# First pair in the order keys, tokens, values; a threshold search whose GpSimd work is released in quarters

## The edit

*Start.* The loads are issued in another order: wk, preg, preb, three tiles of x instead of two (`FIRST = 3`), ctxT of pair 0, ctxN of pair 0, then wv, wq, pair 1 and the rest. TensorE does pair 0's keys ahead of its values; the first half of the values stands ahead of the first scores and the second half behind them. The deviations of pair 0 no longer pass through DRAM: `first_rstd` multiplies each column of `c_rstd`, broadcast as weights, with the identity, and ScalarE copies the bank into `rstd_rows[0]`. The statistics of the other five tiles of x move from `xattn_first` into pair 0's step, between its maxima on VectorE and at the end of its step on GpSimd, and ScalarE's cast of pair 2 goes to the end of that step. The low part of wv moves from VectorE to GpSimd. The products on zeros are 10 and 8 instead of 18.

*Search.* `gate_hi` is gone, and all rounds count on `gate_row`. The counts keep their form; the first round counts 896 tokens when their gates are ready and the last 128 afterwards. In each round the `or` that makes `base` stands behind the verdict instead of behind `thr`. The copies into `gate` and the cast of w1 are done by ScalarE elsewhere. GpSimd's pieces (four of w1, the `info` steps, and w2 now in four) wait for `thr_set`, which VectorE raises as a count begins; the last waits for `eq_bf`. TensorE does products on zeros between votes and in the selection. The rows of expert 0 are transposed into two banks, cast and split by halves.

```diff
+            sp.dma_start(wk[:, :, :], t["wk"].rearrange("(c p) n -> p c n", p=P)).then_inc(wk_in, 16)
...
+            sp.dma_start(x[:, 0:FIRST, :], x_pairs[:, 0:FIRST, :]).then_inc(x0_in, 16)
+            sp.dma_start(ctxT[0][:, :, :], t["ctxT"][:, 0:512].rearrange("(c p) n -> p c n", p=P)).then_inc(ctxT_in[0], 16)
+            sp.dma_start(ctxN[0][:, :, :], t["ctx"][0:512, :].rearrange("(p k) d -> p k d", p=P)).then_inc(ctxN_in[0], 16)
+            for w, n, s in ((wv, "wv", wv_in), (wq, "wq", wq_in)):
+                sp.dma_start(w[:, :, :], t[n].rearrange("(c p) n -> p c n", p=P)).then_inc(s, 16)
+            load_pair(1, 1)
...
             def xattn_first():
                 pe.wait_ge(idle_set, 1)
-                keep_clock(18)
+                keep_clock(10)
                 pe.wait_ge(wk_in, WK_ALL)
                 key_weights()
+                keep_clock(8)
+                pe.wait_ge(wkl_set, 1)
+                pe.wait_ge(cl_set, 1)
+                key_project(0, 0, 0)
+                pe.wait_ge(const_set, 2)
+                zq_transpose(0)
+                key_project(0, 0, 1)
+                first_rstd()
+                pe.wait_ge(wq_in, 16)
+                query_project(0, False)
+
                 pe.wait_ge(wvl_set, 1)
-                pe.wait_ge(const_set, 2)
...
+            def first_rstd():
+
+                pe.wait_ge(rstd_set, 1)
+                for k in range(4):
+                    last = mm(PT[1][:, :].rearrange("p (n k) -> p k n", k=4)[:, k, :], c_rstd[0][:, k:k + 1].to_broadcast([P, P]), ident[:, :],
+                              start=True, stop=True)
+                last.then_inc(rows_mm, 1)

...
                 w = 1 - u
-                pe.wait_ge(k_set, 2 * n + 2)
+                pe.wait_ge(k_set, 2 * n + 1)
                 pe.wait_ge(q_set, n + 1)
                 scores(n, 0)
+                pe.wait_ge(k_set, 2 * n + 2)
+                if isinstance(n, int) and n == 0:
+                    keys_values(0, 0, 1)
                 if proj:
                     at_least(pe, wo_set, n - 1, 1)
                     zq_transpose(n + 1)
+                    if isinstance(n, int) and n == 0:
+                        pe.wait_ge(v_set, 2)
                     keys_values(n + 1, w, 0)
                     keys_values(n + 1, w, 1)
                 else:
...
+            keep_clock(2)
             for k in range(len(SHIFTS)):
-                pe.wait_ge(search_step, 3 * k + 2)
+                pe.wait_ge(enough_set, k + 1)
...
+                else:
+                    keep_clock(5 if k + 1 < len(SHIFTS) else 2)
             pe.wait_ge(route_step, ROUTE["lead"])
             mm(X[:, 0:E], ones_f[:, :], lead[:, :], start=True, stop=True).then_inc(lim_mm, 1)
...
+            keep_clock(1)
             pe.wait_ge(route_step, ROUTE["gt_bf"])
...
+            keep_clock(3)
             pe.wait_ge(route_step, ROUTE["sel_bf"])
             marked(R[1][:, 0:NT * E], sel_bf, True, True).then_inc(slot_mm, 1)
...
-            pe.wait_ge(apT_set, 2 * NT)
+            keep_clock(8)
             slots(0)
             keep_clock(6)
             slots(1)
...
             def xattn_step(n, u, load, proj, post, ahead, second):
                 row_max(n, 0)
                 row_max(n, 1)
+                if not post:
+                    dve.wait_ge(x_in, 16)
+                    query_stats(FIRST, PAIRS, 3)
                 row_max(n, 2)
                 row_max(n, 3)
...
+            def count(tokens, at, into):
+                return v.tensor_scalar(over[:, tokens], gate_row[:, tokens], at.bitcast(FP32), None, ALU.is_ge, ALU.add,
+                                       accum_out=into[:, :])
+
+
+            dve.wait_ge(gate_set, 1)
+            count(slice(0, (NT - 1) * P), offs[:, 0:1], cnt0).then_inc(counted, 1)
             for k, shift in enumerate(SHIFTS):
...
+                if k == 0:
+                    dve.wait_ge(gate_set, 2)
+                    link(count(slice((NT - 1) * P, NT * P), offs[:, 0:1], cnt), counted, 2)
+                    v.tensor_scalar(enough[:, :], cnt[:, :], cnt0[:, :], CAP - 0.5, ALU.add, ALU.is_ge).then_inc(enough_set, 1)
+                    before = offs[:, 1:2]
+                else:
+                    link(count(slice(0, NT * P), thr[:, :], cnt), counted, k + 2)
+                    v.tensor_scalar(enough[:, :], cnt[:, :], CAP - 0.5, None, ALU.is_ge).then_inc(enough_set, 1)
+
+                    link(v.tensor_tensor(base[k % 2][:, :], base[(k + 1) % 2][:, :], delta[:, :], ALU.bitwise_or), base_step, k)
+                    if k + 1 < len(SHIFTS):
+                        v.tensor_tensor(older[:, :], base[k % 2][:, :], offs[:, k + 1:k + 2], ALU.bitwise_or)
+                    before = older[:, :]
                 dve.wait_ge(votes_mm, k + 1)

...
+                    link(v.tensor_tensor(thr[:, :], before, delta[:, :], ALU.bitwise_or), thr_set, k + 1)
+            link(v.tensor_tensor(base[0][:, :], base[1][:, :], delta[:, :], ALU.bitwise_or), base_step, len(SHIFTS))
...
-            evac_exT(0)
+            for q, ready in enumerate((ex0h_set, exh_set)):
+                dve.wait_ge(ready, 1)
+                half = slice(q * P, (q + 1) * P)
+                last = v.tensor_tensor(exT_l[:, :, half], bank[5 + q][:, 0:D].rearrange("p (c n) -> p c n", c=DK),
+                                       exT_h[:, :, half].bitcast(FP32), ALU.subtract)
+            last.then_inc(exT_set, 1)
...
+            pool.wait_ge(h_set, NT)
+            w1_low(0, 0, (0, 1))
+            pool.wait_ge(thr_set, 1)
+            w1_low(0, 0, (2,))
+            pool.wait_ge(thr_set, 2)
+            w1_low(0, 0, (3,)).then_inc(w1la_set, 1)
+            pool.wait_ge(gate_col_set, 1)
...
+            pool.wait_ge(thr_set, 3)
+            part(g.tensor_copy(view[:, :, :, 2], gate[:, :, :]), 1)
...
+            pool.wait_ge(thr_set, 4)
+            part(g.tensor_copy(view[:, :, :, 3], g_rest[:, :, :]), 3)
...
             pool.wait_ge(w2h_set, 1)
-            g.tensor_tensor(w2_l[0][:, :, :], w2[0][:, :, :], w2_h[0][:, :, :].bitcast(FP32), ALU.subtract).then_inc(w2l_first, 1)
+            for k in range(3):
+                pool.wait_ge(thr_set, 5 + k)
+                w2_low_first(k)
+
+            pool.wait_ge(route_step, ROUTE["eq_bf"])
+            w2_low_first(3).then_inc(w2l_first, 1)
```

More of the change, by code:

```diff
@@ L247, in build @@
         gate_set, row_mm, wg_set, base_step = sem("gate_set"), sem("row_mm"), sem("wg_set"), sem("base_step")
-        search_step, votes_mm = sem("search_step"), sem("votes_mm")
+        counted, enough_set, votes_mm, delta_set, thr_set = (sem(n) for n in (
+            "counted", "enough_set", "votes_mm", "delta_set", "thr_set"))
+        ex0_mm, ex0h_set = sem("ex0_mm"), sem("ex0h_set")
         route_step, lim_mm, tie_mm, slot_mm, info_set = sem("route_step"), sem("lim_mm"), sem("tie_mm"), sem("slot_mm"), sem("info_set")
@@ L308, in spread_rstd @@
                 at_least(sp, k_set, 2 * m - 2)
-                sp.wait_ge(rstd_sent, 16 * m + 16)
+                alone(sp)
+                sp.wait_ge(rstd_sent, 16 * m)
                 alone(sp)
@@ L725, in ex_transpose, with first_transpose @@
                 last.then_inc(exT_mm, 1)
+            def first_transpose():
+                for q, (to, done) in enumerate(((bank[5], ex0_mm), (bank[6], exT_mm))):
+                    pe.wait_ge(ex_in[0][q], 16)
+                    for c in range(DK):
+                        last = tr(to[:, c * P:(c + 1) * P], ex[0][q][:, c * P:(c + 1) * P], ident[:, :])
+                    last.then_inc(done, 1)
             def up(e, u):
@@ L883, in xattn_first @@
                 evac_q(0)
+                query(1)
+                ctx_stats(1, 1, 1)
             def xattn_step(n, u, load, proj, post, ahead, second):
@@ L902, in xattn_step @@
                 if proj:
-                    if not post:
+                    if isinstance(n, int) and n == 1:
                         dve.wait_ge(x_rr_set, 2)
@@ L1060, in _ @@
                 link(v.tensor_scalar(delta[:, :], X[:, 0:1], step, -float(1 << shift), ALU.mult, ALU.add),
[L1061 removed]
+                     delta_set, k + 1)
                 if k + 1 < len(SHIFTS):
[L1063 to L1071 removed]
+                    link(v.tensor_tensor(thr[:, :], before, delta[:, :], ALU.bitwise_or), thr_set, k + 1)
+            link(v.tensor_tensor(base[0][:, :], base[1][:, :], delta[:, :], ALU.bitwise_or), base_step, len(SHIFTS))
             least = base[0][:, :].bitcast(FP32)
@@ L1239, in xattn_first @@
                 evac_k(0, 1)
+                evac_v(0, 0, 0)
+                evac_v(0, 0, 1)
             def xattn_step(n, u, load, proj, post, ahead, second):
-                if ahead:
+                if ahead and post:
                     ctx_high(n + 2, u, load + 1 - u)
@@ L1266, in xattn_step @@
                     evac_k(n + 1, 1)
+                if ahead and not post:
+                    ctx_high(n + 2, u, load + 1 - u)
```

(12 more changed lines are left out.)

133 lines of the change are left out of this document (51 added, 82 removed).

## The program it belongs to

```python
def _L0_xattn_ref(Q, K, V, ...):          # Q = layernorm(x), K = V = ctx
    Qn = _layernorm(Q, pre_g, pre_b)
    Kn = _layernorm(K, pre_g, pre_b)
    q, k, v = Qn @ Wq, Kn @ Wk, V @ Wv    # 8 heads of 32
    A = softmax(clip(q k^T / 16, -1e4, 1e4))
    O = _layernorm(A v, ln_g, ln_b)
    return O + gelu(O @ Wo)
...
def _L0_ffn_ref(x, Wg, W1, b1, W2, b2):   # 8 experts, 1024 tokens, k = 256
    S = sigmoid(xt @ Wg).T
    G, I = top_k(S, k)                    # each expert takes its 256 best tokens
    ex = xt[I]
    hid = gelu(ex @ W1 + b1)
    out = (hid @ W2 + b2) * G
    new_x = zeros.at[I].add(out)
```

## The kernel as it stood

| | us |
|---|---|
| median of 3 runs | 378.85 |
| lowest, highest | 376.16, 379.56 |
| the profiled execution | 377.86 |
| its span in the trace | 375.7 |
| TensorE busy | 317.5 (85%) |
| VectorE busy | 270.5 (72%) |
| ScalarE busy | 220.4 (59%) |
| GpSimd busy | 174.7 (47%) |

### Profiler output for the unedited kernel

How to read it: one execution, slowest core, us unless ns; L and a number is a source line. 1 busy time by engine, 2 the same in 40 slices (tenths; PEclk the granted TensorE clock), 3 DMA queues, 4 the chain that set the end, 5 groups by cost and what they waited for, 6 DMA issues and landing times.

```text
span 375.7 us, 8421 instructions
## 1 busy us (share of the span) xinstructions
PE 317.5 (85%) x2858; PEld 266.8 (71%) x2867; DVE 270.5 (72%) x740; ACT 220.4 (59%) x435; POOL 174.7 (47%) x202
## 2 busy tenths in 40 slices
PE   5687999999999988899999984005799999999992
PEld 2676878888788865566667653003699999999992
DVE  3653778787787887889899755985577787686730
ACT  3054774775867857473544466300298889888760
POOL 1248664263372373444444300831528665866433
PEclk9688999999999999999999997555799999999998
DMA  7753065350410104910000010000638668766222
GB/s 246 235 164 113 3 141 163 125 139 3 140 28 0 30 2 133 333 42 22 23 28 28 29 39 33 0 0 1 180 130 232 169 203 282 215 171 211 33 30 28
DMA packets 27310, 38.74 MB, mean 103 GB/s; under 512 B 3728, under 2 KB 20624, under 8 KB 27280
## 3 DMA queue, kind: packets, MB, share of 16 engines
q1 hardware_dynamic: 24208, 34.15, 29.2%
q0 software_dynamic: 3072, 4.20, 5.9%
HBM read 34.12 MB, written 4.21 MB: 102 GB/s over the span
## 4 chain that ended last, share of the span: by engine, by line
PE 63%; DVE 14%; DMA 6%; ACT 5%; issue 4%; POOL 3%; SPq 2%; POOLq 1%; DVEq 0%; ACTq 0%
PE bank L750 4%; PE bank L735 4%; PE bank L751 4%; PE bank L752 4%; PE bank L578 4%; PE bank L737 4%; PE bank L736 4%; DMA shared<-in_ctxT 3%; PE bank L561 3%; PE bank L471 3%; DVE over L1052 3%; PE bank L483 3%; PE bank L460 3%; PE bank L437 2%; PE bank L397 2%
## 5 line engine op out<-in xcount | busy, mean ns | idle before, releaser
L1596 POOL DMA_INDIRECT out<-y,tok_out x16 | 29.6, 1850 | 39.6 <-ACT y L1373 37.5
L1121 DVE TENSOR_TENSOR hid_l<-bank,hid_h 128x512 fp32r<-128x512 f32 x32 | 22.1, 692 | 26.7 <-ACT bank L1395 26.7
L750 PE MATMUL bank<-w_h,hid_h 128*128 128x256 f32 x128 | 37.6, 294 | 0.3 <-DVE hid_l L1121 0.3
L735 PE MATMUL bank<-exT_h,w_h 128*128 128x256 f32 x128 | 37.4, 292 | 0.4 <-DVE exT_l L1114 0.4
L1394 ACT ACTIVATE hid_h<-bank,b 128x256 fp32r<-128x256 f32 x64 | 32.4, 506 | 8.4 <-PE bank L737 8.4
L736 PE MATMUL bank<-exT_l,w_h 128*128 128x256 f32 x128 | 36.7, 287 | 0.0
L737 PE MATMUL bank<-exT_h,w_l 128*128 128x256 f32 x128 | 36.7, 287 | 0.0
L751 PE MATMUL bank<-w_l,hid_h 128*128 128x256 f32 x128 | 36.2, 283 | 0.0
L752 PE MATMUL bank<-w_h,hid_l 128*128 128x256 f32 x128 | 36.1, 282 | 0.0
L1534 POOL TENSOR_TENSOR arena<-skT,head_rows 128x512 f32<-128x512 f32 x16 | 20.1, 1275 | 34.5 <-ACT sqT L1286 34.5
L1192 ACT ACTIVATE arena<-arena,nmx 128x256 f32<-128x256 f32 x64 | 29.1, 504 | 8.7 <-DVE nmx L845 8.5
(11 more groups left out here) (236 smaller groups left out, 969.3 us busy)
## 6 DMA issues: line engine op xcount, KB each, us to landing
shared<-in_w SPq DMA_DIRECT2D x16, 1024.0 KB, 8.8
shared<-in_ctx SPq DMA_DIRECT2D x8, 512.0 KB, 5.2
shared<-in_ctxT SPq DMA_DIRECT2D x8, 512.0 KB, 5.9
shared<-rstd_dram SPq DMA_DIRECT2D x8, 256.0 KB, 4.5
b<-in_b SPq DMA_DIRECT2D x8, 128.0 KB, 3.5
out<-x SPq DMA_DIRECT2D x8, 128.0 KB, 1.7
h_dram<-hh SPq DMA_DIRECT2D x8, 128.0 KB, 1.7
arena<-in_x SPq DMA_DIRECT2D x1, 768.0 KB, 9.4
```

What stands on the lines that cost most here:

```text
L735: mm(to, w1_h[u][:, c, cols], exT_h[:, c, :], start=(c == 0), stop=False)
L750: mm(to, hid_h[:, f, cols], w2_h[u][:, f, :], start=(f == 0), stop=False)
L1121: v.tensor_tensor(hid_l[:, fs, :], bank[k][:, :].rearrange("p (f n) -> p f n", f=2), hid_h[:, fs, :].bitcast(FP32), ALU.subtract).then_inc ...
L1596: g.indirect_dma_start(out[:, :], bass.IndirectOffsetOnAxis(ap=tok_out[u][q][:, :], axis=0), y[u][q][:, :], None, compute_op=ALU.add).then ...
```

## Measured

Run time went down by 3.3%.

The changed kernel takes **365.75 us** (median of 4, 364.99 to 366.00) against 378.92 (median of 4, 376.16 to 379.56) of the kernel before on the same chip: ratio 0.967, 95% interval 0.964 to 0.970, so 13.2 us faster. The prediction said 360.0 and 356 to 368. The profiled execution took 365.93, with a span of 364.2 and a mean granted clock of 0.983. Before it was 377.86, 375.7 and 0.928, so 11.5 us of span are to be accounted for.

The account below looks back on a forecast made before the run. TensorE was taken as full except in the start and in search and selection, where waits and VectorE sums hanging behind GpSimd cost time. Terms 10.3 + 7.1 + 0.5 + 0.8 = 18.7 us gave 360 us, range 356 to 368.

Parts of the forecast that it names:

- First scores, forecast 18 to 19: Sign in the start: pair 0's first scores come at 18 to 19 us (18.5 worked out) instead of 26.9.
- Start, term 10.3: Loads and order of the first pair: second pair's first maximum near 36 instead of 47.25; 10.3 us, from 7 to 11.5.
- The rule weighed there: Search: skill's rule that single-source f32 SBUF operations lock GpSimd out; by it `base` is held 1.2 us in six rounds.
- First verdict, 1.4: Search, first round: 896 columns counted early, 128 after the last sigmoid; verdict at 230.9 instead of 232.30, 1.4 us.
- Rounds, 5.7: Search: rounds of 2.15 us without hangs; seven rounds and 0.9 make 16.0 against 21.7, so 5.7 us.
- Halves, 0.5: Transposition of expert 0's rows by halves: first half is out before the second lands; 0.5 us, bounds 0.3 and 0.6.
- Zeros, 0.8: Products on zeros on TensorE: cover gaps and keep the clock up for expert 0; 0.8 us, from -2 to +1.8.
- The clock at 1.00 from round three to expert 0: Sign in search and selection: TensorE's clock stays at its upper level from the third round until expert 0.
- the third: Rival: loads of pairs 3 and 4 and pair 2's spread rows delay pair 2; half the start lost, 365; chance 0.1.
- The clock stayed up in the start: Negates a rival: TensorE's clock falls in start and search, gain 11.0 us, so 368; chance 0.15.
- GpSimd's pieces left `base` alone: Negates a rival in the search: pieces collide with `base` in six rounds, -0.6 to -7 us, midway 364; chance 0.1.
- the tokens landed in time: Negates a rival in the start: pair 0's tokens land late, slower than before if at 26 us or later; chance 0.02.

Follow-up runs that it names:

- that experiment: The changed kernel with pair 0's deviations spread through DRAM as before instead of by TensorE, keys still first: 370.58 us, ratio 0.981.
- both hangs gone: The changed kernel with pair 1's low part held until the second query is made, and pair 2's deviations ahead of its low part on GpSimd: 368.84 us.
- freeing the query alone: The changed kernel with GpSimd's low part of pair 1 held until VectorE has made the second query: 365.15 us, ratio 0.965.
- the last experiment: The changed kernel with twelve forms of VectorE operations measured behind its end, alone and beside a GpSimd subtraction; its time says nothing.
- the memsets: The changed kernel with 40 small memsets of an unused tile added to GpSimd's program before the self-attention: 363.20 us, ratio 0.960.
- One program: The changed kernel with pair 1's low part held back, the cast of pair 2's tokens in early halves, and the 40 memsets: 362.78 us, ratio 0.959.

## Looking back

### Why the prediction was right in its verdict and 5.8 us off

The terms below are read in the profiled executions, where 18.7 us were forecast and 11.5 measured, 7.2 too much. The medians are only 5.8 off, because the profiled execution of before happened to be 1.1 under its median and that of after 0.2 above. Of the misses above 0.2 us all go one way: 3.1 in the start, 0.4 in the first verdict, 2.2 at the gather, 1.0 from the gather to expert 0's first product, 0.7 from the products on zeros. The likeliest case, 357 to 363, missed; that 365.75 still lies in the range is owed to the width that the rivals gave it.

- **First scores, forecast 18 to 19:** 18.93. Loads, weights, key products, deviations (ready at 13.9, forecast 13.6) and spreading (1.05, forecast 0.9) were right. That the trip through DRAM can't stay once the keys are first is borne out by the 4.8 us of that experiment; that its removal alone would be worth nothing was not run.
- **Start, term 10.3, measured 7.2.** The step that failed is "it is the sums of two SBUF operands that wait for GpSimd's whole instruction". It priced the second query at 0.4, and the sum on pair 2's variances went in with the 7.6 us taken over from before; they took 1.54 and 1.49. The maxima came at 38.46 instead of 36.3. With both hangs gone they came at 37.13, so some 0.8 of the 2.2 is something else: TensorE's value products of pair 1 were to end at 24.4 and ended at 25.50, and VectorE waits for the key products behind them. That wait is also why freeing the query alone gained only 0.2 at the second pair, while freeing the sum gained 1.1. On the way to the sixth pair another 1.6 went (8.8 to 7.16), where the prediction had 0.6: the wait for pair 2's low part, 1.22 on TensorE, stood in no step, though the change puts ScalarE's cast, on which that low part waits, at the end of pair 0's step. Its share can't be told apart from that of the spread rows.
- **The rule weighed there.** The trace shows the count at 1.28 beside GpSimd and the query at 1.54 instead of 0.41. The Trainium skill (SBUF — State Buffer, Practical consequences) draws this very line: copies, casts and scalings of an SBUF source can enter the mode that takes the shared pair, the form that writes out its accumulator and the reductions can't. The trace agrees, with 2.08, 0.48 and 0.42 us in the last experiment. So it never spoke against the released pieces beside a count, as the prediction had it; it spoke against the query and the sum, which the prediction left at their own length. I took one row, that of the count, as a proof against the rule for all. The second proof was none: the 1.12 of "no stretching" was the 4.49 divided by four (measured, a quarter takes 1.27).
- **First verdict, 1.4, measured 1.04.** The last tile's logits took 1.23 us instead of 0.85, because TensorE's clock was at 0.50 to 0.55 there (222 to 224 us) in this execution. Where they took 0.71 (with the memsets) the gain is 1.5.
- **Rounds, 5.7, measured 5.78.** Counts 2.14 apart, `lead` 15.92 after the verdict, `base` and `older` at 0.15 and 0.16: right, and the release was needed (2.9 us).
- **Halves, 0.5.** From the gather to the last `exT_l` 6.12 us before, 5.73 with the clock up: 0.4, right. In the changed kernel 5.93, and expert 0 starts another 0.7 later. The sign named for it, exT done within 0.9 of the last rows, did not come: from their transposition (253.94) to the end of `exT_l` (255.48) pass 1.5, and 1.3 with the clock up.
- **Zeros, 0.8, measured near nothing** (366.16 without, 365.75 with). "The clock at 1.00 from round three to expert 0" missed its last step: a gap of 3.16 us that these products don't reach.
- **No term: the first gather, -2.16.** The prediction took as given that GpSimd, idle and waiting, goes on 1.1 us after its tokens as in before.
- **Rivals.** The number of the third (365, from half of the start lost) was hit by luck: 3 us of the start were lost, some 1.3 of them at the second pair to hangs that this rival doesn't name, and 2.2 more at the gather. What may be its own, the spread rows, is within the 1.6 above. The clock stayed up in the start, GpSimd's pieces left `base` alone, the tokens landed in time.

### What to carry to other kernels

Before a long GpSimd instruction is put beside VectorE, go through every VectorE operation in that stretch by where it reads: only SBUF, without an accumulator, a reduction or statistics, means it may wait for the whole GpSimd instruction, even at 128x4. When two edits that work singly give less together, look for an instruction packet in the gap that grew: here 40 harmless instructions further up took it out of the gap. Follow in a diff also the steps that are moved only in passing; the cast of pair 2 became a bound.

### What the runs showed that I had not expected

- A fetch of GpSimd's code (one packet of 0.01 MB) that falls between the tokens and the gather costs some 2.1 us, and goes away with 40 instructions added ahead of the self-attention, 100 us earlier.
- One program spreads by 4.3 us (360.87 to 365.17), with a mean clock of 0.987 to 0.969; the same wait of 1.89 us was followed by a fall in one execution and not in another.
- While the loads of the start were in flight, pair 0's deviations took 3.3 us to be written to DRAM (2 KB) and 4.9 to come back spread.
